# Tail of a top-32 attention on one core: the last pair's probabilities on DVE alone, and unread matmuls in PE's waits

## The edit

The reciprocal of the last pair's sums moves ahead into DVE's last window. ACT scales that pair's exponentials by it, in place, and DVE makes `prob` in one operation per tile, in place of a mask on DVE and a product on POOL. The last residual is an addition on DVE that reads the projection from PSUM; ACT's copy and POOL's addition for that sample go. PE gets matmuls whose results nobody reads (128 x 128 weights, 512 columns, float16): 4 before the turns of the end of the attention and 18 in and behind them, and 16 at the head of the last stage, once 8 of the 12 scatters have landed.

```diff
+        def unread(pe, ps, n):
+            for _ in range(n):
+                pe.matmul(ps[:, :], wh[0][:, 0:P], wh[0][:, :], start=True, stop=True)
...
-                    def turn(b, p):
+                    def turn(b, p, between=0):
...
                         for i in range(2):
+                            if i:
+                                unread(pe, bank[5], between)
                             pe.wait_ge(p_prob, 3 * n + 2 * i + 1)
...
-                    turn(B - 1, 2)
+                    pe.wait_ge(s_ht, 2)
+                    unread(pe, bank[5], 4)
+                    turn(B - 1, 2, 4)
+                    unread(pe, bank[5], 1)
                     weigh(B - 1, 2)
                     turn(B - 1, 3)
+                    unread(pe, bank[5], 2)
                     weigh(B - 1, 3)
+                    unread(pe, bank[5], 2)
                     project(B - 1)
+                    unread(pe, bank[5], 3)
                     pe.wait_ge(p_h3, B)
                     pe.wait_ge(c_tpb, NP * B)
                     pe_center(pe, EARLY, NTT)
                     pe_turn(pe, 8, NTT)
+                    unread(pe, bank[5], 6)
...
+                    act.wait_ge(d_rz, NW)
+                    act.wait_ge(c_e, 3 * NW)
+                    for i in range(NT):
+                        act.activation(ex[:, NP - 1, i, :], ex[:, NP - 1, i, :], ACT.Copy,
+                                       scale=rz[:, NP - 1, i:i + 1]).then_inc(c_e, 1)
                     copy_turned(B - 1, 2)
                     copy_turned(B - 1, 3)
                     copy_sums(B - 1)
-                    copy_product(B - 1)
...
+                            mask(*divmod(n - 1, NP))
+                            if n == NW - 1:
+                                inverse(B - 1, NP - 1)
...
-                    mask(B - 1, 3, NT)
+                    dve.wait_ge(p_prob, 3 * (NW - 1))
+                    dve.wait_ge(s_tpb, NW - NP)
+                    for i in range(NT):
+                        dve.wait_ge(c_e, 3 * NW + i + 1)
+                        dve.wait_ge(d_top, OPS * (NW - 1) + 21 + i + 1)
+                        dve.scalar_tensor_tensor(prob[:, NP - 1, i, :], rest[:, NP - 1, i, :], NEG, ex[:, NP - 1, i, :],
+                                                 ALU.is_equal, ALU.mult).then_inc(p_prob, 1)
+                    dve.wait_ge(p_h3, B - 1)
+                    dve.wait_ge(s_wo, B)
+                    dve.tensor_tensor(h_res3[:, cols(B - 1)], out_ps[:, 0:T], h_res2[:, cols(B - 1)], ALU.add)\
+                       .then_inc(p_h3, 1)
...
-                    kept(B - 1, 3, nd=NT)
-                    residual(B - 1)
...
+                    pe.wait_ge(s_put, 16 * 8)
+                    unread(pe, bank[7], 16)
```

More of the change, by code:

```diff
@@ L1258, in top, with inverse, mask @@
                                                   (rest if rnd else s_sb)[:, r, i, :], NEG).then_inc(d_top, 1)
-                    def mask(b, p, nd=ND):
+                    def inverse(b, p):
+                        dve.wait_ge(c_e, 3 * (4 * b + p) + 3)
+                        dve.reciprocal(rz[:, p, :], zsum[:, p, :]).then_inc(d_rz, 1)
+                    def mask(b, p):
                         n = 4 * b + p
-                        dve.wait_ge(c_e, 3 * n + 3)
-                        dve.reciprocal(rz[:, p, :], zsum[:, p, :]).then_inc(d_rz, 1)
-                        for i in range(nd):
+                        inverse(b, p)
+                        for i in range(ND):
                             dve.wait_ge(d_rz, n + 1)
@@ L1272, in window, with between @@
                     def window(n):
-                        top(*divmod(n, NP), (lambda: mask(*divmod(n - 1, NP))) if n else None)
+                        def between():
+                            mask(*divmod(n - 1, NP))
+                            if n == NW - 1:
+                                inverse(B - 1, NP - 1)
+                        top(*divmod(n, NP), between if n else None)
                     def first_combine(k):
@@ L1302, in bias, with kept @@
                                 .then_inc(p_nb, 1)
-                    def kept(b, p, parts=range(NT), nd=ND):
+                    def kept(b, p):
                         n, r = 4 * b + p, p
-                        for i in parts:
-                            if i >= nd:
+                        for i in range(NT):
+                            if i >= ND:
                                 wait_alone(pool, d_top, OPS * n + 21 + i + 1)
@@ L1314, in kept @@
                                 wait(pool, s_tpb, n - NP + 1)
-                            if i < nd:
+                            if i < ND:
                                 pool.wait_ge(d_keep, ND * n + i + 1)
```

## The computation

```python
# h: (8, 192, 128), image tokens and text tokens after an embedding
h = h + lstm(layernorm(h))                    # 192 steps
h = h + experts_of_the_sample(layernorm(h))   # 2 of 8 experts for each sample
# attention, 8 heads of 16, 32 weights kept in each row
A = softmax(Q @ K.T / 4);  vals, idx = top_k(A, 32)
tkA = zeros_like(A).at[idx].set(vals)         # not normalised again
h = h + (tkA @ V) @ W_o.T
# routed feed forward: each token goes to the one expert with the largest logit
h = h + sum(where(idx_k == e, gate * (relu(x @ W1[e] + b1[e]) @ W2[e] + b2[e]), 0))   # x = layernorm(h), gate = 1
```

## Baseline

| what | value |
|---|---|
| median of three runs | 733.74 us |
| profiled execution, its time and its span | 737.34 us, 735.5 us |
| PE, DVE, ACT, POOL busy over the span | 71%, 64%, 51%, 24% |
| last MATCH_REPLACE8 starts; first op of the ranking stage (ACT) starts | 642.91 us; 656.39 us |
| last op of PE and last ACT copy of the attention start, take | 654.41 us, 1.06 us; 655.51 us, 0.60 us |
| indirect DMA instructions on POOL, first and last of 12 | 662.58 us, 676.71 us |
| first block's load issued; PE turns it | 679.98 us; 682.31 us |

### One profiled run, no edit

One profiled execution on the slowest core, in us unless ns is written; L12 is line 12 of the kernel. 1 busy time (PEld: TensorE's weight loads), 2 busy tenths in 40 slices (PEclk: granted clock), 3 DMA queues, 4 the chain that ended last, 5 costly groups with the idle time before them and its releaser, 6 DMA issues. The chain is left out here.

```text
span 735.5 us, 17593 instructions
## 1 busy us (share of the span) xinstructions
PE 519.4 (71%) x4737; PEld 414.0 (56%) x4738; DVE 470.0 (64%) x2415; ACT 378.7 (51%) x1627; POOL 178.6 (24%) x347
## 2 busy tenths in 40 slices
PE   7667666666676666774686888787869786650896
PEld 4555555555555555551554666665656554540796
DVE  5455555555555555545087878989999899921342
ACT  6555455454554545544445656657565664420463
POOL 5200000000000000000006345364555454416143
PEclk9555555555555555557657757779786775655798
DMA  4740000000000000000301101011020000002231
GB/s 151 270 126 0 0 0 0 0 0 0 0 0 0 0 0 0 0 0 0 116 1 59 59 0 60 1 59 35 25 59 2 0 2 1 2 0 86 72 92 44
DMA packets 14624, 24.31 MB, mean 33 GB/s; under 512 B 3392, under 2 KB 8640, under 8 KB 14448
## 3 DMA queue, kind: packets, MB, share of 16 engines
q1 hardware_dynamic: 12976, 20.95, 9.1%
q0 software_dynamic: 1184, 2.83, 1.1%
q10 hardware_dynamic: 416, 0.01, 0.0%
HBM read 18.45 MB, written 5.32 MB: 32 GB/s over the span
## 5 line engine op out<-in xcount | busy, mean ns | idle before, releaser
L589 PE MATMUL bank<-h,wh 128*128 128x8 f16 x2304 | 93.3, 171 | 94.8 <-DVE h L543 94.2
L589 PEld LDWEIGHTS bank<-h,wh 128*128 128x128 f16 x2304 | 76.6, 105 | 114.8 <-DVE h L543 114.2
L132 PE MATMUL bank<-xn_in,wi 128*128 (+1 forms) x392 | 119.4, 398 | 0.7 <-DVE xn_in L380 0.7
L562 ACT ACTIVATE sig_ig<-bank 128x16 f32<-128x16 f32 x192 | 35.5, 185 | 133.8 <-PE bank L589 133.8
L534 DVE SCALAR_TENSOR_TENSOR cell<-sig_ig 128x8 f32<-128x8 f32 x192 | 32.4, 169 | 103.7 <-ACT sig_ig L562 103.7
L132 PEld LDWEIGHTS bank<-xn_in,wi 128*128 128x128 f32 x392 | 97.8, 309 | 1.1 <-issue 1.0
L1257 DVE MATCH_REPLACE8 rest<-m,rest 128x192 f32<-128x192 f32 x288 | 95.6, 341 | 0.0
L1252 DVE MAX8 m<-rest 128x8 f32<-128x192 f32 x288 | 83.5, 344 | 0.0
L674 POOL MEMSET ones<- 8x128 f32 x1 | 0.2, 194 | 297.9 <-POOLq L487 297.9
L1319 POOL TENSOR_TENSOR prob<-keep,ex 128x192 f32<-128x192 f32 x96 | 55.3, 590 | 25.7 <-DVE keep L1269 21.4
L543 DVE TENSOR_TENSOR_SCAN h<-mul,add 128x40 f16<-128x40 f32 x192 | 46.5, 242 | 18.8 <-ACT add L577 0.7
(11 more groups left out here) (241 smaller groups left out, 1084.6 us busy)
## 6 DMA issues: line engine op xcount, KB each, us to landing
ew<-expert SPq DMA_DIRECT2D x16, 258.0 KB, 2.9
xw<-expert SPq DMA_DIRECT2D x1, 4112.0 KB, 14.5
ew<-expert SPq DMA_DIRECT2D x16, 256.5 KB, 3.5
scr_x<-blank SPq DMA_DIRECT2D x1, 2441.5 KB, 20.4
xs<-scr_x SPq DMA_DIRECT2D x19, 128.5 KB, 2.0
tw<-tokw SPq DMA_DIRECT2D x1, 512.0 KB, 3.8
x_sb<-xT SPq DMA_DIRECT2D x1, 512.0 KB, 5.5
h_in<-txtT SPq DMA_DIRECT2D x1, 512.0 KB, 6.7
```

Of the source, the lines that this page charges most:

```text
L132: pe.matmul(o, wi[:, j * P:(j + 1) * P], xn_in[:, cols], start=(j != 2), stop=False, skip_group_check=True)
L589: mm = pe.matmul(gate_out(j, k, q * B, (q + 1) * B), wh[w][:, j * P:(j + 1) * P], h16[:, :, part], start=False, stop=False, skip_group_che ...
```

## A guess before measuring

It took PE at the low clock to bound two stretches, the attention's end and the first blocks. Gains of 2.2 and some 3.0 us, summed as 5.2 to 5.6 off 733.74, gave 728.3 us, range 725.0 to 732.8.

## Measured

About level: a run takes 0.38% less time than it did.

The changed kernel took 732.58 us (median of 20 runs, 729.38 to 736.05) against 734.24 us before (20 runs, 731.70 to 739.43). The ratio is 0.9962, 95% interval 0.9944 to 0.9981: about 2.8 us faster, half of what was forecast. The profiled executions lie further apart (spans 728.7 and 735.5 us). Most of that is scatter: DVE's last MATCH_REPLACE8 ended at 638.69 us in the one and 643.25 in the other, and up to there the change adds to DVE one reciprocal, and to ACT and PE work that DVE does not wait for. So stretches are compared here, each from its own start.

A forecast was written before the change was run, and what follows sets the result against it.

The forecast's parts named there:

- the sixteen ahead of the first block: Head of the last stage: unread matmuls last 5.6 to 7 us from about 675 us, fitting before 682.3 us.
- this half: Head of the last stage: if the clock has risen by the first block, some 3.0 us saved.
- What the high clock gives at the head: First blocks: two groups of hidden matmuls save 0.95 us each, first output about 0.8, turns 0.3; some 3.0 us.
- The attention's end: Chain PE, ACT, PE after DVE's last round: 3.8 us shorter with the residual, 2.6 after overruns, counted as 2.2.
- The unread matmuls were priced at 0.35 us each: Attention's end: price of each unread matmul, from twelve that took 4.19 us.
- the two and three ahead of the last waits: Attention's end: these unread matmuls overrun the last waits by about 0.7 us.
- The six at the end: End of the attention: 2.1 us of unread matmuls, finishing about when ACT has squared and copied, or 0.5 us later.
- The other term: Attention's end: the clock may not hold despite the unread matmuls, so 2.2 us was counted in place of 2.6.
- The fall before the change: Kernel before, attention's end: granted clock fell near 643.2 us, as the chain PE, ACT, PE began.
- the work moved to DVE: Attention's end: weights on DVE gain little; the residual there drops some 0.6 us of PE's wait.
- the residual on DVE: Attention's end: drops a copy and a hop, some 0.6 of the 1.15 us that PE waited for it.
- the last pair's weights on DVE: Attention's end: gain little, as PE turns the last pair only when its sums of the pair before are through.

## Afterwards

### Why the prediction was wrong

The forecast was a gain of 5.2 to 5.6 us, and 2.8 us was measured (ratio 0.9962, 0.9944 to 0.9981). The main cause of the gain is the high clock in the chain that ends the attention: from DVE's last MATCH_REPLACE8 to the ranking stage it took 10.33 us, where it was 13.14 before and 12.46 with the moves to DVE and no unread matmul. The main cause of the miss is that the 16 unread matmuls at the head of the last stage lie on the path: by the trace they held up the first block's turn by 3.9 us (6.19 us from the load's issue to the turn, 2.33 before) and gave back 3.1 (first turn to the third block's hidden matmuls 4.75 us, 7.83 before).

**The step that failed: "the sixteen ahead of the first block last 5.6 to 7 us from about 675 us, and so fit before 682.3 us".** Their duration was right, 6.30 us in the changed kernel. Their start was taken from the semaphore in the source, which asks for 8 of 12 scatters. But they stand in the program of a stage, and that starts when every engine has ended the stage before; POOL's last work there is the twelfth scatter, whose instruction ended at 670.05 us. In the changed kernel PE's first unread matmul started at 672.51 us, 0.05 us after the first load's issue. With the same 16 and the same wait put into the stage before, PE passed it 5.95 us ahead of the load's issue. So the gate was the stage's start, not the eighth scatter. Taking the 16 out left 1.1 us less from issue to third block (9.81 us against 10.94), and doubling them to 32 added 3.2 us to it and moved the ratio from 0.9962 to 1.0027. The forecast had minus 3.0 us from this half; the two traces show plus 0.8, and that is more than the whole miss.

**What the high clock gives at the head was sized rightly, by the trace of before.** The forecast had 3.0 us for the two groups of hidden matmuls, the first output and the turns; from the first turn to the third block's hidden matmuls it fell from 7.83 to 4.75 us, by 3.1. This size is not fixed, though: in the two other kernels with nothing unread ahead of the first block the same stretch took 7.49 and 6.61 us. The clock rose there 6.9 and 5.1 us after the first turn, and 7.9 before. Against those the 16 buy 1.9 to 2.7 us and cost about 4.

**The attention's end gained more than was counted, 2.8 us (13.14 to 10.33) against 2.2.** Two terms were off, and in opposite ways. The unread matmuls were priced at 0.35 us each, after twelve at the program's start that took 4.19 us, and the two and three ahead of the last waits were to overrun them by 0.7 us. They did not: with two unread matmuls between them the last product and the projection lie 0.59 us apart (642.56 + 1.46 to 644.61), and 0.58 with none; the projection and the centring, with three between them, 0.52 (644.61 + 0.92 to 646.05), and 0.52 with none. The 0.35 us is a mean over both levels of the clock, as the last section shows. The six at the end did hold the stage open, by 0.3 us: the ranking stage's first operation came 0.59 us after ACT's last copy, and 0.29 before. The other term is the clock. The forecast set 0.4 us aside for its falling. It did fall in the changed kernel's profile, from about 640.4 to 643.8 us, and that cost 1.1 us. Where it held, as in all four other traces with the same unread matmuls, the attention's end took 9.23 or 9.24 us, a gain of 3.9. The fall before the change was read wrongly too, at about 643.2 us as the chain began; the windows give 642.4, and the chain was at the low clock either way.

**Right at the low clock: the work moved to DVE is worth little.** It was put at 0.6 us, all from the residual on DVE; the last pair's weights on DVE were to give next to nothing. With that work moved and no unread matmul the attention's end took 12.46 us, 0.68 less than before, and PE's wait for the residual fell from 1.15 to 0.52 us. The last pair's weights gave nothing visible, as PE was still multiplying the pair before. At the high clock this is not shown: in the changed kernel without the 16, where the clock held, PE began the last pair's turn 1.64 us after the last MATCH_REPLACE8, and before the change POOL was through with that pair's three tiles only after 2.23 us. No run has the unread matmuls with the weights left on POOL.

**Sum.** Minus 2.8 us at the attention's end, plus 0.8 at the head and minus 0.15 in the ranking stage (23.59 to 23.44 us) make 2.2 us off. That is inside the measured 1.4 to 4.1. The other 4.6 us by which the two profiled spans differ (735.5 and 728.7) were there when DVE's last MATCH_REPLACE8 ended.

**Open.** Whether the 16 cost time in the median run is less sure than in the traces. The kernel before with the 16 added and nothing else had a ratio of 0.9975 (0.9953 to 0.9996), though its trace had the same delay and 11.18 us from issue to third block. The changed kernel with every unread matmul taken out had 0.9969 (0.9938 to 1.0000), hardly worse than with them (0.9962), though its attention's end was 2.1 us longer: the times alone do not show what the unread matmuls are worth, and the split between the two halves rests on the traces. The moment at which the last MATCH_REPLACE8 ended lay between 638.7 and 647.0 us in eight traces of nearly the same code up to there, so a few runs can lean by more than the 1 us in question. Why the clock moves as it does was not tried.

### What to carry to other kernels

A semaphore wait tells when work can start only within its own stage. If the code stands in a stage that begins with a join of all engines, work meant for a wait has to be put into the stage before, where the engine is really idle; the check is one row, the filler's start beside the start of what it should precede. Matmuls whose results nobody reads paid where they stood in waits of a running chain: with them and the clock held, the attention's end took 9.23 us, and 12.46 without. On the path they cost more than they bought, 3.9 us for 3.1. Put into a long wait that ends in an idle gap, they did not delay the work, but the clock fell again before or soon after the work began, and a gain was not shown. For effects of 1 us under a scatter of several, compare stretches of the trace from a common start, not spans.

### What was unexpected of the hardware

The clock can fall after PE has taken up its work again. With the 16 in the ranking stage, behind 8 scatters, ended at 671.3 us and the first turn at 674.04, it stayed at 1.00 over the gap and fell at about 676.6 us, when PE had been at work again for over 2.5 us; it was back before the third block at 680.45 us. So the first block's hidden matmuls took 1.13 us and the second's 2.00. With the 16 behind 6 scatters, ended at 674.94 us and the first turn at 680.63, it had fallen by 680 us already, and both groups took 2.05.

In the changed kernel the first unread matmuls at the head of the last stage start 0.43 us apart, at the low clock (the weight loads at 672.89, 673.32 and 673.75 us). With 32 of them the last 19 weight loads, from 678.87 us on at a granted clock of 1.00, take 3.98 us, 0.21 us each. The Trainium skill, in "TensorE: Matmul & The Clock Gate", section "Wait — 56ns, not 53.3ns?", gives 426.7 ns from start to start for 512 columns at 1.2 GHz and 215.7 ns at 2.4 GHz; both traces agree.

At the start of the program the granted clock of the windows does not fit the matmuls. In the kernel before the change, twelve unread matmuls ran from 1.18 to 5.37 us, and every window from 0 to 7 us reads 1.00. But their weight loads start 0.43 us apart from 1.58 to 3.71 us, the spacing of the low clock, and only from 4.12 us on about 0.21 apart. The 0.35 us is the mean of the two.
